# Fewer mixture-of-experts groups inside the first attention, more beside the second, and two row copies dropped

### Which function is being tuned?

```python
x = x + ln(causal_attention(ln(x)))   # 16 heads of 8, over the 512 positions of each sequence
x = x + ln(experts(ln(x)))            # 8 experts 128 -> 512 -> 128, the best 2 of each row kept by a mask
x = x + ln(cope_attention(ln(x)))     # 16 heads of 8, over the 16 sequences at each of the 512 positions
x = x + ln(inner_ffn(ln(x)))          # 128 -> 64, 16 relus for each of the 64, -> 128
```

### What was edited?

All 16 groups become four sequences of one chunk, in the order of `ORDER`. Five groups, 160 items, lie inside the first attention, an item on every second step from row 5, quad 3, on. Gates are made there for six groups. The third part gets four steps of 16 items without attention, and attention steps 0 to 11 hold 24 items each (three of every four `k`). Inside the steps GpSimd's pieces are now placed by `k` as well, the expert bank is copied out where the items pass the end of a group, and the turned rows for keys and queries are written to `kept` by ScalarE and read there by TensorE, without `xs`.

```diff
-FIRST_ITEM_ROW, HIDDEN_AT = 3, (0, 2, 3, 5, 7)
-ROW_GROUPS = 8
-ROW_ITEMS = 4 * E * ROW_GROUPS
-GATES_IN_ROW = {2: 0, 3: 1, 5: 2, 6: 3, 8: 4, 9: 5, 11: 6, 13: 7, 15: 8}
-HIGH_AFTER = {(2, 3): 0, (4, 2): 1, (5, 0): 2, (7, 2): 3, (9, 1): 4, (10, 3): 5, (12, 1): 6, (13, 0): 7, (15, 3): 8}
+ORDER = [(0, 0), (1, 0), (0, 1), (1, 1), (0, 2), (1, 2), (0, 3), (1, 3)] + [(c, r) for c in (2, 3) for r in range(R)]
+EARLY = 5
+EARLY_ITEMS = 4 * E * EARLY
+FIRST_ITEM_STEP = 32 * 5 + 24
+GATES_IN_ROW = {5: 0, 6: 1, 9: 2, 10: 3, 13: 4, 14: 5}
+HIGH_AFTER = {(5, 3): 0, (7, 3): 1, (9, 3): 2, (11, 3): 3, (13, 3): 4, (15, 3): 5}
...
     def block(j):
-        return x_t[:, :, j, :] if j < ROW_GROUPS else t.x[:, first_tile(j):first_tile(j) + G, :]
+        first = S * ORDER[j][0] + G * ORDER[j][1]
+        return t.x[:, first:first + G, :]
...
 def item_at(b, w, s):
-    if b < FIRST_ITEM_ROW or s not in HIDDEN_AT:
-        return None
-    return len(HIDDEN_AT) * (QUADS * (b - FIRST_ITEM_ROW) + w) + HIDDEN_AT.index(s)
+    g = STEPS * (QUADS * b + w) + s - FIRST_ITEM_STEP
+    return g // 2 if g >= 0 and g % 2 == 0 else None
...
-                    if item is not None and item % (E * F) == 22:
+                    if item is not None and item % (E * F) == 28:
                         m.a_expert_rows(act, item // (E * F) + 1)
...
-                    if gates == 0 and w == 3 and s in (2, 4):
-                        m.p_weighted_rows(pool, s // 2 - 1)
+                    if gates == 0 and w == 2 and s == 6:
+                        m.p_weighted_rows(pool, 0)
...
-                    if item is not None and item % F == 0 and item // F + 2 < E * ROW_GROUPS:
-                        m.p_weighted_rows(pool, item // F + 2)
+                    if item is not None and item % F == 2 and item < EARLY_ITEMS:
+                        m.p_weighted_rows(pool, item // F + 1)
...
+    def index_at(self, k):
+        if self.items == 16:
+            return k if k < 16 else None
+        if self.items == 24:
+            return 3 * (k // 4) + k % 4 if k < 32 and k % 4 < 3 else None
+        return None
     def hidden_at(self, k):
...
+        n = self.index_at(k)
+        return None if n is None else self.first_item + n
     def product_at(self, k):
...
+        n = self.index_at(k)
+        if n is None and self.items:
+            n = {16: {16: 16, 17: 17}, 24: {32: 24, 33: 25}}[self.items].get(k)
+        return None if n is None or n < 2 else self.first_item + n - 2
 def all_steps():
...
+    item = EARLY_ITEMS
+    steps = [Step(item, 16, keys=0, gates=6), Step(item + 16, 16, keys=1),
+             Step(item + 32, 16, summed=5, keys=2, gates=7), Step(item + 48, 16)]
+    gates = {0: 8, 1: 9, 3: 10, 4: 11, 5: 12, 7: 13, 8: 14, 9: 15}
+    summed = {0: 6, 2: 7, 3: 8, 4: 9, 6: 10, 7: 11, 8: 12, 10: 13, 11: 14, 12: 15}
     for i in range(GROUPS + 1):
...
+        steps.append(Step(item + 64 + 24 * i, 24 if i < 12 else 0, summed=summed.get(i),
+                          keys=i + 3 if i < GROUPS - 3 else None, gates=gates.get(i),
+                          attend=i if i < GROUPS else None, finish=i - 1 if i > 0 else None))
...
         def pe_queries(pe, i):
-            pe.wait_ge(s_xs, i + 1)
...
-                mm = pe.matmul(m2[:, j * P:(j + 1) * P], xs[:, j * P:(j + 1) * P], t.w_at[:, 0:D], start=True, stop=True)
+                mm = pe.matmul(m2[:, j * P:(j + 1) * P], kept[:, i % R, j * P:(j + 1) * P], t.w_at[:, 0:D], start=True, stop=True)
...
                 if k == 7 and keys is not None:
-                    a_copy(act, m.xn1_t2[:, :], m1[:, :], s_m1, fill_of["turn", keys], s_m1_read)
+                    if keys >= R:
+                        act.wait_ge(s_k, 4 * (keys - R + 1))
+                    a_copy(act, kept[:, keys % R, :], m1[:, :], s_m1, fill_of["turn", keys], s_m1_read)
...
+                if item is not None and item % (E * F) == 28 and item < E * F * (GROUPS - 1):
+                    m.a_expert_rows(act, item // (E * F) + 1)
                 if item is not None:
                     m.a_relu(act, item, h_bank[item % 2])
+                if item is not None and item % (E * F) == 1 and item > EARLY_ITEMS + 1:
+                    m.a_total(act, item // (E * F) - 1, y_bank)
...
+            for k in range(E * F + 2):
+                if k == 2 and step.summed is not None:
+                    m.p_sum_root(pool, step.summed)
+                if k == 5 and keys is not None:
...
+                if k == 9 and step.gates is not None:
+                    m.p_row_root(pool, step.gates)
+                if k == 16 and finish:
...
+                if k == 20 and finish:
...
+                    if item % F == 0 and (x + 2) % E > 1:
+                        m.p_weighted_rows(pool, x + 2)
...
```

More of the change, by code:

```diff
@@ L746, in pe_row @@
                     before, item = item_at(*step_before(b, w, s)), item_at(b, w, s)
-                    if before is not None and before < ROW_ITEMS:
+                    if before is not None and before < EARLY_ITEMS:
                         m.pe_expert(pe, before, y_bank)
-                    if item is not None and item < ROW_ITEMS:
+                    if item is not None and item < EARLY_ITEMS:
                         m.pe_hidden(pe, item, h_bank, item)
@@ L1166, in all_steps @@
-def all_steps():
[L1167 to L1170, removed]
-    for i in range(GROUPS + 1):
[L1172 to L1179, removed]
+    def index_at(self, k):
[4 more added lines that the diff above has]
+        return None
@@ L1658, in p_rstd, with p_step @@
             pool.tensor_tensor(nm[:, :], nm[:, :], r[:, :], ALU.mult).then_inc(s_rstd, 1)
-        def p_step(pool, step):
+        def p_step(pool, step, before):
             i = step.attend if step.attend is not None else GROUPS
             finish, keys = step.finish is not None, step.keys
[L1663 to L1666, removed]
@@ L1677, in p_step @@
[L1677 to L1687, removed]
@@ L1688, in p_step @@
[L1688 to L1692, removed]
-                await_(pool, passed["pool"], s_m2_read, before_m2(i) + 1)
-                norm2(1)
-            for x in ahead[3:]:
-                m.p_weighted_rows(pool, x)
-            if finish:
-                await_(pool, passed["pool"], s_mixed_scaled, i)
-                norm2(2)
-            for x in following:
-                m.p_weighted_rows(pool, x)
+            for k in range(E * F + 2):
+                if k == 2 and step.summed is not None:
+                    m.p_sum_root(pool, step.summed)
+                if k == 5 and keys is not None:
+                    if keys > 0:
+                        await_(pool, passed["pool"], s_xn1, keys)
+                    p_rstd(pool, mv1, rstd1, shift1, s_var1, s_shift1, s_rstd1, keys + 1)
+                if k == 9 and step.gates is not None:
+                    m.p_row_root(pool, step.gates)
+                if k == 16 and finish:
+                    await_(pool, passed["pool"], s_m2_read, before_m2(i) + 1)
+                    norm2(1)
+                if k == 20 and finish:
+                    await_(pool, passed["pool"], s_mixed_scaled, i)
+                    norm2(2)
+                item = step.hidden_at(k)
+                if item is not None:
+                    x = item // F
+                    if item == step.first_item and item % (E * F) == 0 and before is not None and before.gates == x // E:
+                        m.p_weighted_rows(pool, x)
+                        m.p_weighted_rows(pool, x + 1)
+                    if item == EARLY_ITEMS:
+                        m.p_weighted_rows(pool, x + 1)
+                    if item % F == 0 and (x + 2) % E > 1:
+                        m.p_weighted_rows(pool, x + 2)
+                    if item % (E * F) == 30 and item < E * F * (GROUPS - 1) and step.gates != x // E + 1:
+                        m.p_weighted_rows(pool, x + 1)
+                        m.p_weighted_rows(pool, x + 2)
@@ L1738, in _ @@
             def _(pool):
-                for step in steps:
-                    p_step(pool, step)
+                for before, step in zip([None] + steps, steps):
+                    p_step(pool, step, before)
             @block.sync
```

39 lines of the change are left out of this document (6 added, 33 removed).

### Where does the old version spend its time?

How to read it: one execution, slowest core, us unless ns; L and a number is a source line. 1 busy time by engine, 2 the same in 40 slices (tenths; PEclk the granted TensorE clock), 3 DMA queues, 4 the chain that set the end, 5 groups by cost and what they waited for, 6 DMA issues and landing times. The chain is left out here.

```text
span 3008.3 us, 39550 instructions
## 1 busy us (share of the span) xinstructions
PE 2251.4 (75%) x13325; PEld 1303.5 (43%) x13325; DVE 1828.0 (61%) x3363; ACT 1114.0 (37%) x2437; POOL 789.9 (26%) x1462
## 2 busy tenths in 40 slices
PE   3788999999999999998985675866676765444443
PEld 1233454545444454444663454544454543222222
DVE  3455444444444444441118887878888888888884
ACT  0334445555455555554332332233332333222212
POOL 3223333333333333323221213131221211111110
PEclk6588999999999999998997887878888887676666
DMA  5323222222321222200000000000000000000000
GB/s 135 75 55 74 58 48 57 58 58 58 72 51 46 45 58 48 58 16 15 29 29 29 0 32 4 4 32 4 29 4 4 32 4 4 2 3 4 4 4 7
DMA packets 87820, 101.31 MB, mean 34 GB/s; under 512 B 11065, under 2 KB 82369, under 8 KB 83521
## 3 DMA queue, kind: packets, MB, share of 16 engines
q1 hardware_dynamic: 80770, 94.42, 12.7%
q10 hardware_dynamic: 6848, 4.36, 0.6%
HBM read 68.35 MB, written 29.62 MB: 33 GB/s over the span
## 5 line engine op out<-in xcount | busy, mean ns | idle before, releaser
L758 DVE TENSOR_REDUCE maxima<-scores 128x2 f32<-128x1024 f32 (+3 forms) x512 | 421.9, 824 | 675.7 <-PE scores L631 674.3
L864 ACT ACTIVATE probs<-turned 128x512 f32<-128x512 f32 (+3 forms) x1024 | 391.1, 437 | 236.7 <-PE turned L649 159.6
L952 POOL TENSOR_SCALAR_AFFINE_SELECT probs<-probs 128x256 f32<-128x256 f32 x512 | 210.5, 411 | 784.5 <-ACT probs L864 780.5
L474 PEld LDWEIGHTS rest_bank<-w,hidden 128*128 128x128 f32 x2048 | 289.0, 209 | 89.3 <-issue 78.1
L474 PE MATMUL experts_bank<-w,hidden 128*128 128x128 f32 x2048 | 289.4, 284 | 21.6 <-ACT hidden L462 21.4
L474 PE MATMUL rest_bank<-w,hidden 128*128 128x128 f32 x2048 | 296.6, 293 | 8.6 <-ACT hidden L462 8.6
L462 ACT ACTIVATE hidden<-rest_bank 128x512 f32<-128x512 f32 x256 | 151.1, 596 | 372.2 <-PE rest_bank L456 247.8
L456 PE MATMUL rest_bank<-xe,w 128*128 128x512 f32 x512 | 273.4, 622 | 14.1 <-POOL xe L445 14.1
L474 PEld LDWEIGHTS experts_bank<-w,hidden 128*128 128x128 f32 x2048 | 250.0, 191 | 68.1 <-ACT hidden L462 42.2
L456 PE MATMUL hidden_bank<-xe,w 128*128 128x512 f32 x512 | 273.7, 616 | 0.0
L462 ACT ACTIVATE hidden<-hidden_bank 128x512 f32<-128x512 f32 x256 | 153.0, 598 | 253.7 <-issue 184.8
(11 more groups left out here) (233 smaller groups left out, 3541.5 us busy)
## 6 DMA issues: line engine op xcount, KB each, us to landing
mask_all<-mask_scratch SPq DMA_DIRECT2D x32, 1024.0 KB, 4.9
stack_q<-parts_q SPq DMA_DIRECT2D x96, 128.0 KB, 2.4
stack_k<-parts_k SPq DMA_DIRECT2D x96, 128.0 KB, 2.4
q_stack<-stack_q SPq DMA_DIRECT2D x32, 384.0 KB, 5.9
k_stack<-stack_k SPq DMA_DIRECT2D x32, 384.0 KB, 9.1
x<-in_L_attn_batch_dram SPq DMA_DIRECT2D x16, 256.0 KB, 5.5
w<-in_L_ffn_W_dram ACTq DMA_DIRECT2D x16, 256.0 KB, 3.2
out_dram<-x SPq DMA_DIRECT2D x16, 256.0 KB, 2.3
```

What stands on the lines that cost most here:

```text
L474: mm = pe.matmul(bank[:, n * P:(n + 1) * P], m.hidden[:, q % 4, n * P:(n + 1) * P], t.w2[:, k, :], start=False, stop=(k == E * F - 1), ski ...
L758: dve.tensor_reduce(mx[:, w % 2, :, p, qt], s_bank[:, :, 0:(qt + 1) * P], AX.X, ALU.max)\
L864: act.activation(probs[:, 2 * p + e, KEYS_AT[kt]:KEYS_AT[kt] + width], st_bank[:, e, 0:width], ACT.Exp, scale=SCALE).then_inc(s_exp, 1)
L952: pool.affine_select(out=diagonal, in_=diagonal, compare_op=ALU.is_ge, fill=0.0, base=0, pattern=[[0, 2], [1, P]], channel_multiplier=-1). ...
```

### What were the times without the change?

| | us |
|---|---|
| median of 3 runs | 3009.26 |
| lowest and highest | 3005.31, 3012.39 |
| the profiled execution | 3010.11 |
| its span on the core | 3008.3 |
| TensorE matmul busy (75%) | 2251.4 |
| VectorE busy (61%) | 1828.0 |
| ScalarE busy (37%) | 1114.0 |
| GpSimd busy (26%) | 789.9 |

### What was predicted before the run?

TensorE was taken to bound the first attention's quads with items and the prelude, VectorE the second attention's steps. 3010.1 - 117 (first attention) - 28 (prelude) + 34 (steps) = 2899 us, range 2860 to 2955.

### What happened to the run time?

Run time went down by 4.4%.

The changed kernel takes 2876.87 us (median of 3 runs, 2872.72 to 2881.41) against 3009.26: a ratio of 0.9561, interval 0.9532 to 0.9591. It is 4.4% faster; the forecast was 2899 in a range of 2860 to 2955, so 22 us too high.

A forecast was written before the change was run, and what follows sets the result against it.

The forecast's parts named there:

- First attention, -117: First attention: 96 items and three groups' gates leave, 6.0 us saved per four-item row; -117 us, bounds -140 and -70.
- full price: First attention: an item taken out saves its whole 1.75 us of TensorE, so 6.9 us a row; straight line gives 3.9.
- Prelude, -28: Prelude of 64 items instead of 80: first logits 156 to 158 us after first product, against 186.2; -28 us.
- Step 0, +1: Second attention's step 0, first logits to peak: 53.7 us stay, plus 1 us for a later tanh behind the relus.
- Steps 1 to 12, +33: Second attention: three more gates 11.7, three more sums 7.2, both meeting 3, 104 more items 11; +33 us.
- signs of being wrong: Among them: VectorE waiting for TensorE before reading the step's result or before the queries, and peaks over 97 us apart.
- Row copies, nothing: GpSimd's row copies, 0.61 us each, are removed; none is on the chain, so no time is gained.
- the loop did not hold the first attention: Rival: loop through maxima and exponentials sets first attention's pace; 3.9 us a row, empty quads 18.5, -70, 2946 us; chance 0.17.
- The case of more gain: Rival, first attention: items leave at full price and empty quads take 15.4 us; 2876 us; chance 0.12.
- GpSimd does not block VectorE at every weighted row: Rival claimed it does, in the second attention's steps: 28 further rows at 1.0 us each, 2920 us; chance 0.06.
- TensorE does not bound the steps: Rival claimed it does: second attention's eight more items a step paid whole, 168 us for 11, 3056 us; chance 0.04.
- The clock stayed: Rival claimed thinned quads of the first attention lose TensorE's clock, 4.3 us more each for forty, 172; 3071 us; chance 0.03.

The follow-up runs named there:

- uneven four: Changed kernel with its four items of a quad on steps 0, 2, 3 and 7 in place of 0, 2, 4 and 6: 2932.03 us, ratio 0.9744.
- two-step runs: First attention's item halves two steps apart instead of one: on the changed kernel 2868.40 us, the kernel before 2988.77, the uneven four 2905.04.
- cut items: Changed kernel with every third item of groups 7 to 15, 90 in all, cut to one column of each product: 2859.85 us, ratio 0.9506.

### Why was the prediction right, and by how much its terms were off?

Direction and stages held, and the mechanism did in the prelude and, by and large, in the steps; in the first attention the forecast had half of it. By its own steps, within spans (3008.3 less 133.2 is 2875.1):

- *First attention, -117:* measured -140.0, its outer bound and the whole of the miss. The empty rows were right, and the clock stayed at 1.00 with four items. The mis-sized step is what a row's four items save, where 6.0 was taken between 6.9 and 3.9. In rows 8 to 15 it is 9.2 a row (77.5, less the forecast's 4.2 for one row with gates fewer, over eight rows).

  The uneven four split this in two. They stand where the five of before stood, without the one on step 5, and their rows take 632.0: 34.3 less than before. By the same reckoning that is 3.8 a row, about the lower price, 3.9 (the order of the groups and the rows with gates differ too, which no run takes apart). The other 43.2 us, 5.4 a row, came with the even placing. The forecast took the end of the doubled steps as a reason to go near the full price and had no term for the placing beyond that. That its range held is in part luck: fewer items alone gave less than forecast, and the placing more than made up for it.

  On TensorE, rows 8 to 15 lost 67.4 us of busy time and 10.1 of idle time. One row with gates fewer is 2.6 of the busy time (80.91 less 78.27 in the two rows of before from 353.2 and 433.7); 64.8 over 32 items is 2.03 an item (1.99 without a group's bias products, 1.15 us in the earlier trace rows), not the 1.75 of the earlier trace rows. That price came from the prelude, where like products follow one another. In a quad a bfloat16 product mostly follows, and the start-to-starts are longer, here 0.99 and 1.01 us, on the timeline of PE in the changed kernel:

```profile
853.17 1.06 PE L471 MATMUL experts_bank<-w,hidden 128*128 128x128 f32 x8
854.16 0.34 PE L645 MATMUL turned<-q_stack,k_stack 51*128 51x384 bf16 x2
...
854.77 1.08 PE L453 MATMUL hidden_bank<-xe,w 128*128 128x512 f32 x2
855.78 0.34 PE L645 MATMUL turned<-q_stack,k_stack 51*128 51x384 bf16 x2
```

  An item's 2.03 us are won whole only with the even placing. From before to the uneven four TensorE's busy time falls by 50.6, 1.5 an item without the gates, and its idle time rises from 28.1 to 44.4. Of the relu's part the two-step runs show 7.1 us in these rows on the kernel before and 19.6 of the uneven four's 43.2; on the changed kernel 6.8 us went, where the relu's waits had been only 1.5. The rest of the placing's price stays open.
- *Prelude, -28:* measured 186.2 to 158.4, -27.8.
- *Step 0, +1:* measured -3.6; the reason stays open.
- *Steps 1 to 12, +33:* measured +38.6. A step with a sum was forecast at 90 to 91 and is 92.3 to 93.6; one with gates at 92 and is 89.2; both together at 94 to 95 and are 94.1 to 97.7. The items cost more (0.19 each or above by experiment, 0.11 forecast), by way of VectorE's waits for TensorE. The prediction let the step's result come 5 us later on TensorE and be due 7 us later; in six steps it came too late, by 7.5 us in all. That was among its signs of being wrong, and so were peaks over 97 us apart, which two steps with gates and a sum have. In the last step, with a sum and no items, this wait is 2.3 us, just what its 92.1 has above the 89.8 of the earlier trace rows. Weighted rows that meet VectorE add to the steps as well: without them step 10 takes 91.1 in place of 93.6. Why gates cost less stays open.
- *Row copies, nothing:* shown, to 2 or 3 us.
- *The rivals:* the loop did not hold the first attention (with four items PE is busy 570.79 of 588.80), though with the uneven four a row saves no more than that rival had. The case of more gain, 2876, had its time, but by another way than the empty quads at 15.4: those rows came out as forecast or a little slower. GpSimd does not block VectorE at every weighted row. TensorE does not bound the steps: 1.4 us for the cut items of a step is far from 9.3. The clock stayed: 1.00 with four items; of the rows between the adds shown only the empty ones fell, to 0.79 and 0.72, and took 66.4 and 67.7 all the same. The Trainium skill ("TensorE: Matmul & The Clock Gate", "What's actually happening") has activity release the throttle; these rows agree in that the clock fell where the items had gone altogether, and not where four had stayed.

### What carries over to other kernels?

When work is spread over a software loop, look at where it stands as well as at how much it is: with the same four items in a quad the kernel took 55 us more on uneven steps. Taking one item of five out won 0.9 us where the others stayed in place, and 2.3 where they were spread evenly. Look too at how many steps its halves have between them: one step more for the engine in the middle brought the first attention of the kernel before 12.5 us, with no work saved. Take the price of an instruction from the stretch that it leaves, not from one where its like stand back to back: an item was 1.75 us of TensorE in a row of its kind and 2.03 among other products. And move work to the stage that another engine fills, where an item cost some 0.2 us, until the waits that it used to cover lie open.

### What was not expected of the hardware?

Two float32 products in one step and none in the next ran as fast as one in each, once neither had to wait (2868.40 against 2876.87). And TensorE's busy time for as many matmuls differs with their placing, 567.92, 570.79, 582.32 and 587.63 us in the four placings of the same eight rows, at a granted clock of 0.98 to 1.00; the lowest has a clock of 0.99, so the clock alone does not explain it. Nor are the products longer: added up line by line, TensorE is busy 696.1 us in the changed kernel's rows and 696.0 in the uneven four's. They overlap less there.
